# Gathering the weighted sums of all eight key heads in one PSUM bank

### What does this kernel compute?

```python
def attention(q, k, v):                       # B=16, S=128, E=256, QH=32, KVH=8, D=8, G=4
    qh = q.reshape(b, s, KVH, G, D).transpose(0, 2, 3, 1, 4)
    kh = k.reshape(b, s, KVH, D).transpose(0, 2, 1, 3)
    vh = v.reshape(b, s, KVH, D).transpose(0, 2, 1, 3)
    scores = einsum('bkgsd,bktd->bkgst', qh, kh) / sqrt(D)
    attn = softmax(scores, axis=-1)
    return einsum('bkgst,bktd->bkgsd', attn, vh).transpose(0, 3, 1, 2, 4).reshape(b, s, E)

def ffn(x, up, down, up_scale, down_scale, output_scale):
    hidden = relu(einsum('bsd,hd->bsh', x, sign(up)) * up_scale)
    return einsum('bsh,dh->bsd', hidden, sign(down)) * down_scale * output_scale

x = x + tanh(g_xattn[0]) * attention(layernorm(x), ctx, ctx)
x = x + tanh(g_ffn[0]) * ffn(layernorm(x), ...)
```

### What does the change do?

The value tile V of the key heads 4 to 7 gets its 8 value columns and the column of ones at 16 to 24 of its 32 columns, and zeros in 0 to 15; heads 0 to 3 keep theirs at 0 to 8. The sums of the second half are then added to those of the first in the same bank PO. One copy, four transposes and one reciprocal of 32 denominators per batch follow; the multiplication stays in two instructions. The copy is in slot 2, the transposes are in slot 4, the reciprocal in slot 6 and both multiplications in slot 7 of the step behind. Semaphore values are counted per batch where they were counted per half.

```diff
--- before.py
+++ after.py
@@ -70,7 +70,7 @@
         MT = [sb(f"MT{i}", [32, 128], fp16) for i in range(2)]
         P = [sb(f"P{i}", [128, KVH, G * 128], fp32) for i in range(2)]
         OS = [sb(f"OS{i}", [128, G * 128], fp32) for i in range(2)]
-        RC = [sb(f"RC{i}", [128, G, 4], fp32) for i in range(2)]
+        RC = [sb(f"RC{i}", [128, G, 4, 2], fp32) for i in range(2)]
         AO = [sb(f"AO{i}", [128, 2, 4, G, D], fp32) for i in range(2)]
         ST1 = sb("ST1", [128, B, 6], fp32)
         MV1 = sb("MV1", [128, B, 2], fp32)
@@ -254,7 +254,7 @@
                     shift_rows(t, 1, par)
                 if has(tt, 1):
                     if tt == -1:
-                        sp.wait_ge(v_ready, 3)
+                        sp.wait_ge(v_ready, 7)
                     if tt is None or tt >= 1:
                         sp.wait_ge(pv_done, 2 * t)
                     sp.dma_start(V[nxt][:, :, :], VA[:, bass.ds(t + 1, 1), :].rearrange(
@@ -280,9 +280,12 @@
             nc.gpsimd.affine_select(out=IDF[:, :], in_=IDF[:, :], compare_op=ALU.not_equal, fill=1.0, base=0,
                                     pattern=[[-1, 128]], channel_multiplier=1).then_inc(ident, 1)
             nc.gpsimd.memset(HALF[:, :], -0.5).then_inc(x1_ready, 1)
-            va = VA[:, :, :].rearrange("p b (j c) -> p (b j) c", c=32)
-            nc.gpsimd.memset(va[:, :, D:D + 1], 1.0).then_inc(v_ready, 1)
-            nc.gpsimd.memset(va[:, :, D + 1:32], 0.0).then_inc(v_ready, 1)
+            va = [VA[:, :, s * 128:s * 128 + 128].rearrange("p b (j c) -> p b j c", c=32) for s in range(2)]
+            nc.gpsimd.memset(va[0][:, :, :, D:D + 1], 1.0).then_inc(v_ready, 1)
+            nc.gpsimd.memset(va[1][:, :, :, 16 + D:17 + D], 1.0).then_inc(v_ready, 1)
+            nc.gpsimd.memset(va[0][:, :, :, D + 1:32], 0.0).then_inc(v_ready, 1)
+            nc.gpsimd.memset(va[1][:, :, :, 0:16], 0.0).then_inc(v_ready, 1)
+            nc.gpsimd.memset(va[1][:, :, :, 17 + D:32], 0.0).then_inc(v_ready, 1)
 
             def inverse_roots(n):
 
@@ -307,7 +310,7 @@
                     pool.wait_ge(ve2_ready, 1)
                     nc.gpsimd.tensor_tensor(RS2[:, :], VE2[:, :], HALF[:, 0:GB], ALU.pow).then_inc(rs2_ready, 1)
                 if has(tt, -1):
-                    pool.wait_ge(ao_ready, 2 * t)
+                    pool.wait_ge(ao_ready, t)
                     xb = X[:, bass.ds(t - 1, 1), :].rearrange("p o f -> p (o f)")
                     nc.gpsimd.tensor_tensor(xb, xb, AO[1 - par][:, :, :, :, :].rearrange("p h c g d -> p (h c g d)"),
                                             ALU.add).then_inc(x1_ready, 1)
@@ -342,8 +345,11 @@
                 act.wait_ge(ld_ctx[0], 16)
                 act.wait_ge(ld_ctx[1], 16)
                 act.wait_ge(tx_ready, 1)
-                nc.scalar.mul(VA[:, :, :].rearrange("p b (j c) -> p (b j) c", c=32)[:, :, 0:D],
-                              CTX[:, :, :].rearrange("p b (j d) -> p (b j) d", d=D), TX[:, 0:1]).then_inc(v_ready, 1)
+                for s in range(2):
+                    nc.scalar.mul(
+                        VA[:, :, s * 128:s * 128 + 128].rearrange("p b (j c) -> p b j c", c=32)[:, :, :, 16 * s:16 * s + D],
+                        CTX[:, :, s * 32:s * 32 + 32].rearrange("p b (j d) -> p b j d", d=D),
+                        TX[:, 0:1]).then_inc(v_ready, 1)
 
             def keys_out(i):
 
@@ -437,9 +443,7 @@
                         nc.scalar.copy(UT[:, 0, :], SBANK[0][:, 0:1024]).then_inc(wt_act, 1)
                     if c == 2 and has(tt, -1):
                         act.wait_ge(pv_done, 2 * t)
-                        if tt != 1:
-                            act.wait_ge(otr_done, 2 * t - 2)
-                        nc.scalar.copy(OS[1][:, :], PO[:, :]).then_inc(os_ready, 1)
+                        nc.scalar.copy(OS[1 - par][:, :], PO[:, :]).then_inc(os_ready, 1)
                     if tt in (0, 1) and c in (1, 4):
                         sign(1, 2 * tt + c // 4)
                     if tt == B - 2 and c == 1:
@@ -466,11 +470,6 @@
                             act.wait_ge(t_done, NC * t + 4)
                         nc.scalar.copy(QT[par][:, 0:2, :].rearrange("p a n -> p (a n)"),
                                        PQh[:, 0:1024]).then_inc(qt_ready[0], 1)
-                    if c == 5 and has(tt, 0):
-                        act.wait_ge(pv_done, 2 * t + 1)
-                        if tt is None or tt >= 1:
-                            act.wait_ge(otr_done, 2 * t - 1)
-                        nc.scalar.copy(OS[0][:, :], PO[:, :]).then_inc(os_ready, 1)
                 if tt == HEAD[-1]:
                     act.wait_ge(nb_ready, len(STAT))
             steps(act, step)
@@ -663,21 +662,23 @@
                 nc.vector.tensor_copy(QT[par][:, 2 * r:2 * r + 2, :].rearrange("p a n -> p (a n)"),
                                       PQh[:, 0:1024]).then_inc(qt_ready[r], 1)
 
-            by_head = PX[:, :].rearrange("p (g c r) -> p g c r", g=G, c=4)
-
-            def reciprocals(b, hf):
-
-                dve.wait_ge(otr_done, 2 * b + hf + 1)
-                nc.vector.reciprocal(RC[hf][:, :, :], by_head[:, :, :, D]).then_inc(rc_ready, 1)
-
-            def normalise(b, hf, par, old):
-                dve.wait_ge(rc_ready, 2 * b + hf + 1)
+            by_head = PX[:, :].rearrange("p (g c s r) -> p g c s r", g=G, c=4, s=2)
+
+            def reciprocals(b, par):
+
+                dve.wait_ge(otr_done, b + 1)
+                nc.vector.reciprocal(RC[par][:, :, :, :], by_head[:, :, :, :, D]).then_inc(rc_ready, 1)
+
+            def normalise(b, par, old):
+                dve.wait_ge(rc_ready, b + 1)
                 if old:
                     dve.wait_ge(x1_ready, b)
-                nc.vector.tensor_tensor(
-                    AO[par][:, hf, :, :, :].rearrange("p c g d -> p g c d"), by_head[:, :, :, 0:D],
-                    RC[hf][:, :, :].rearrange("p g (c o) -> p g c o", o=1).to_broadcast([128, G, 4, D]),
-                    ALU.mult).then_inc(ao_ready, 1)
+                for s in range(2):
+                    last = nc.vector.tensor_tensor(
+                        AO[par][:, s, :, :, :].rearrange("p c g d -> p g c d"), by_head[:, :, :, s, 0:D],
+                        RC[par][:, :, :, s:s + 1].to_broadcast([128, G, 4, D]),
+                        ALU.mult)
+                last.then_inc(ao_ready, 1)
 
             def step(t, par, tt):
                 nxt = 1 - par
@@ -693,20 +694,16 @@
                         shift_out(t, 1, tt == 0)
                     if c == 3 and has(tt, 1):
                         shift_high(t + 1, 0, nxt, tt == -1)
-                    if c == 3 and has(tt, -1):
-                        reciprocals(t - 1, 0)
                     if c == 3 and has(tt, 1):
                         shift_low(t + 1, 0, nxt)
-                    if c == 4 and has(tt, -1):
-                        normalise(t - 1, 0, nxt, tt is None or tt >= 3)
                     if c == 5 and has(tt, 1):
                         shift_out(t + 1, 0, tt == -1)
-                    if c == 7 and has(tt, -1):
-                        reciprocals(t - 1, 1)
+                    if c == 6 and has(tt, -1):
+                        reciprocals(t - 1, nxt)
                     if c == 7 and has(tt, 1):
                         shift_high(t + 1, 1, nxt, False)
                     if c == 7 and has(tt, -1):
-                        normalise(t - 1, 1, nxt, False)
+                        normalise(t - 1, nxt, tt is None or tt >= 3)
                     if c == 7 and has(tt, 1):
                         shift_low(t + 1, 1, nxt)
                     if tt == -1 and c == 0:
@@ -840,13 +837,13 @@
 
                 for c in range(4):
                     last = nc.tensor.matmul(PO[32 * c:32 * c + 32, :], V[par][:, 4 * hf + c, :],
-                                            P[par][:, 4 * hf + c, :], start=True, stop=True)
+                                            P[par][:, 4 * hf + c, :], start=hf == 0, stop=hf == 1)
                 last.then_inc(pv_done, 1)
 
-            def queries_back(b, hf):
-                pe.wait_ge(os_ready, 2 * b + hf + 1)
+            def queries_back(b, par):
+                pe.wait_ge(os_ready, b + 1)
                 for g in range(G):
-                    last = nc.tensor.transpose(PX[:, g * 128:(g + 1) * 128], OS[hf][:, g * 128:(g + 1) * 128], IDF[:, :])
+                    last = nc.tensor.transpose(PX[:, g * 128:(g + 1) * 128], OS[par][:, g * 128:(g + 1) * 128], IDF[:, :])
                 last.then_inc(otr_done, 1)
 
             def shift_back(b, hf):
@@ -936,25 +933,21 @@
                     if c == 0 and has(tt, 1):
                         pe.wait_ge(qt_ready[0], t + 2)
                         stack(t + 1, 1)
-                    if c == 2 and has(tt, -1):
+                    if c == 4 and has(tt, -1):
                         if tt != 1:
-                            pe.wait_ge(ao_ready, 2 * t - 2)
```

(13 more changed lines are left out.)

### What does the profiler show before the change?

The page is one execution under the profiler, slowest core; times in us unless marked ns, Lnnn a source line. Parts: engine busy times, 40 slices in busy tenths (PEclk is TensorE's granted clock), DMA queues, the critical chain, the costliest instruction groups (busy, mean ns, idle before and its releaser), DMA issues.

```text
span 239.8 us, 5987 instructions
## 1 busy us (share of the span) xinstructions
PE 206.2 (86%) x1882; PEld 122.3 (51%) x1882; DVE 194.8 (81%) x499; ACT 179.7 (75%) x313; POOL 52.2 (22%) x51
## 2 busy tenths in 40 slices
PE   0828997719999999999999999989999999899992
PEld 0826664314545554545455545543466567466561
DVE  7598689806998999999989999999487987969535
ACT  2165599907999999999999999878677475683870
POOL 5053112041233123312331233111130020020000
PEclk9975559968999999999999999999999999999997
DMA  2988020101021202110111022000000200200202
GB/s 66 243 276 316 1 68 26 46 1 44 27 70 48 67 25 67 66 47 25 67 62 51 25 67 68 24 24 4 0 4 0 87 4 0 88 0 0 88 3 88
DMA packets 17501, 13.68 MB, mean 57 GB/s; under 512 B 5840, under 2 KB 17232, under 8 KB 17488
## 3 DMA queue, kind: packets, MB, share of 16 engines
q1 hardware_dynamic: 15872, 13.37, 17.2%
q10 hardware_dynamic: 1616, 0.14, 0.5%
HBM read 4.86 MB, written 2.10 MB: 29 GB/s over the span
## 4 chain that ended last, share of the span: by engine, by line
PE 31%; DVE 30%; issue 24%; POOL 5%; DMA 5%; ACT 2%; DVEq 2%; SPq 0%; ACTq 0%; POOLq 0%
DVE NM L633 11%; PE PO L842 6%; PE PT L1019 4%; DMA CTX<-in_ctx 4%; PE PS L901 4%; PE PS L828 4%; PE PQ L819 3%; DVE QT L663 3%; DVE YS L776 2%; POOL QS L299 2%; DVE HP L628 2%; PE PT L836 2%; DVE RC L671 2%; PE PO L1019 2%; PE PX L1019 2%
## 5 line engine op out<-in xcount | busy, mean ns | idle before, releaser
L633 DVE TENSOR_REDUCE NM<-PS 128x4 f32<-128x512 f32 x128 | 86.5, 679 | 17.8 <-PE PS L828 16.5
L408 ACT ACTIVATE P<-PT 128x512 f32<-128x512 f32 x128 | 74.5, 607 | 3.6 <-PE PT L836 2.8
L836 PE MATMUL PT<-QT,KTT 64*128 64x512 f16 x128 | 49.7, 391 | 1.6 <-ACT P L408 1.3
L828 PE MATMUL PS<-KTS,QT 64*128 64x128 bf16 x512 | 47.6, 227 | 2.5 <-DVE NM L633 1.0
L828 PEld LDWEIGHTS PS<-KTS,QT 64*128 64x128 f16 x512 | 28.7, 97 | 37.8 <-DVE NM L633 26.6
L299 POOL TENSOR_TENSOR QS<-Q,QS 128x768 f16<-128x768 f32 x16 | 26.3, 1641 | 43.4 <-ACT QS L414 36.4
L842 PE MATMUL PO<-P,V 128*32 128x512 f32 x256 | 35.0, 619 | 0.0
L628 DVE TENSOR_TENSOR HP<-HF,HP 128x512 f16<-128x512 f32 x32 | 22.4, 702 | 12.3 <-ACT HP L378 12.1
L369 ACT ACTIVATE HF<-PS,UN 128x512 f32<-128x512 f32 x24 | 16.5, 688 | 18.2 <-PE PS L901 16.1
L819 PE MATMUL PQ<-IDH,QS 128*128 128x128 f16 x256 | 21.9, 234 | 6.5 <-POOL QS L299 6.5
L312 POOL TENSOR_TENSOR X<-X,AO 128x256 f32 (+1 forms) x16 | 11.6, 726 | 66.7 <-DVE AO L677 66.7
(11 more groups left out here) (107 smaller groups left out, 291.3 us busy)
## 6 DMA issues: line engine op xcount, KB each, us to landing
X<-in_x SPq DMA_DIRECT2D x4, 512.0 KB, 7.5
KTS<-KTA SPq DMA_DIRECT2D x16, 128.0 KB, 2.0
KTT<-KTA SPq DMA_DIRECT2D x16, 128.0 KB, 2.0
V<-VA SPq DMA_DIRECT2D x16, 128.0 KB, 2.0
out<-X SPq DMA_DIRECT2D x16, 128.0 KB, 1.7
UW<-in_L_ffn_up_weight SPq DMA_DIRECT2D x1, 1024.0 KB, 6.0
DW<-in_L_ffn_down_weight SPq DMA_DIRECT2D x1, 1024.0 KB, 9.7
QT<-MT SPq DMA_DIRECT2D x32, 8.0 KB
```

The lines of the kernel that those rows point to most:

```text
L408: nc.scalar.activation(P[par][:, c, :], PT_[c % 2][:, :], ACT.Exp, scale=SCALE).then_inc(exp_done, 1)
L633: nc.vector.tensor_reduce(NM[par][:, c // 4, c % 2, c // 2 % 2, :], PS_[c % 2][:, :].rearrange("p (g t) -> p g t", g=G), AX.X, ALU.max, ne ...
L828: last = nc.tensor.matmul(PS_[c % 2][:, g * 128:(g + 1) * 128], QT[par][rows, c // 2, g * 128:(g + 1) * 128], KTS[par][rows, c // 2, :], s ...
L836: nc.tensor.matmul(PT_[c % 2][:, :], KTT[par][rows, c // 2, :], QT[par][rows, c // 2, :], start=True, stop=True).then_inc(t_done, 1)
```

### How long did it take before?

| | |
|---|---|
| median of 3 runs | 240.13 us (239.18 to 240.5) |
| profiled execution | span 239.8 us |
| TensorE busy | 206.2 us (86%) |
| VectorE busy | 194.8 us (81%) |
| ScalarE busy | 179.7 us (75%) |
| GpSimd busy | 52.2 us (22%) |
| chain that ended last | PE 31%, DVE 30%, issue 24%, POOL 5%, DMA 5% |

### What did the forecast say?

The prediction saw no leading engine in the attention loop, with TensorE, VectorE and ScalarE about equally busy. It took 0.45 us off each of 14 steps, 6.3 us: 240.1 - 6.3 = 233.8 us, range 230.3 to 238.0.

### Did it help?

Run time went up by 0.97%.

| | before | changed |
|---|---|---|
| median, measured together, 10 runs each | 239.34 us (238.48 to 241.18) | 241.45 us (240.5 to 243.79) |
| ratio | | 1.0097 (95% interval 1.0064 to 1.0131) |
| span of the profiled execution | 239.8 us | 239.3 us |
| one attention step, mean of ten | 7.965 us | 8.189 us |

The kernel became about 1% slower: 2.1 us between the medians, 2.3 us by the ratio. The two spans stand the other way round because TensorE was granted different clocks in the first 60 us of the two profiled executions. From 20 to 30 us the granted clock was 0.50 in that of before, the lower of the two levels (1.2 and 2.4 GHz), and 0.83 on average in that of the changed kernel; in the 10 us ahead of this TensorE was busy 4.8 and 4.0 us. The attention steps ran at a granted clock of 1.00, the upper level, in both, so they are compared by themselves.

A forecast was written before the change was run, and what follows sets the result against it.

The forecast's parts named there:

- No engine leads, so less work on all three shortens the step: Attention loop: TensorE, VectorE and ScalarE busy 97.9, 97.5 and 97.5 of 104 us; cutting all three shortens the 7.96 us step.
- The sizes removed: Per attention step: one ScalarE copy, 0.59 us; one VectorE reciprocal, 0.25 us or somewhat less; four TensorE transposes, 0.66 us.
- VectorE's stall at GpSimd shrinks: Scaling of the shifts, 0.70 us, waits for GpSimd's subtraction; 0.59 us less on ScalarE can bring that forward.
- The four transposes fit into 0.47 us in which TensorE was idle, so they cost nearly nothing: Ahead of the transpose of the shifts: the four remaining transposes fill TensorE's 0.47 us idle time, most costing nothing.
- 0.45 us less per step, 6.3 us in all: Attention loop: about 0.6 us removed, dependences keep some, the extra multiply 0.2; expected 0.45 us per step over 14 steps.
- The second multiply delays the other shift: Second half of the step: the second multiply stands ahead of the shift's low part; the extra multiply costs 0.2 us.
- The way to a slower kernel: Transposes wait for the copy, hold back shifts and queries; multiply delays other shift: 0.35 us per step, 245 us; slower 0.07.
- Nothing at the start or the end: Outside the steps: two additional clears and the split multiply of the values cost only tenths of a microsecond.

### Why was the prediction wrong?

The main cause: the change kept four transposes per batch and put them into slot 4, at the head of a stretch that TensorE bounds, and it put both multiplies into slot 7, between the two parts of the shift. The shift is what the row maxima become: VectorE forms a high and a low part in slots 3 and 7, and TensorE transposes them. In the mean of ten steps the way to the shift of slot 3 became 0.49 us shorter (4.17 to 3.68 us). But this shift then waited 0.65 us for TensorE instead of 0.05, and the way from its transpose to the shift of slot 7 became 0.11 us longer. A step of the attention went from 7.965 to 8.189 us, and the kernel from 239.34 to 241.45 us (ratio 1.0097). With the same reduced work, but the transposes in slot 2 of the next step and the multiplies in slot 4, a step took 7.744 us and the kernel 237.14.

Point by point:

- **No engine leads, so less work on all three shortens the step.** Per step the busy times fell by 0.44 us on ScalarE, 0.17 on VectorE and 0.06 on TensorE, and the step became longer. Three nearly full engines are no evidence that each piece of work lies on the path. In the kernel before, three of the four transposes of slot 2 could be left out for nothing (7.960 against 7.965 us per step), while the same three in slot 6 were worth 0.16 us. The change removed four of each and added four in slot 4, where leaving three out is worth 0.33 us. The prediction took 0.66 us off TensorE's work per step; on the path it was a trade of cheap places for a dear one.
- **The sizes removed.** The copy was right (0.583 us). The reciprocal was not: one of 32 elements takes 0.348 us, two of 16 took 0.247 each, so 0.15 us went and not 0.25.
- **VectorE's stall at GpSimd shrinks.** This was right. Over ten steps VectorE's scalings of the shifts (two per step) took 7.4 us before and 4.0 after. The stalled one ends with GpSimd's subtraction in both kernels, at 117.93 and 117.91 us before, at 116.54 and 116.51 after, and within 0.04 us of it in each of the ten steps. The Trainium skill, in "SBUF — State Buffer", section "Who interferes with whom", describes ports that VectorE and GpSimd share and that one instruction can hold alone until its end, and it has `tensor_scalar` among the operations that can contend. The traces agree with this; no run took GpSimd's instruction away.
- **The four transposes fit into 0.47 us in which TensorE was idle, so they cost nearly nothing.** This is the step that failed. The idle time stood just before the transpose of the shifts, and it existed because VectorE was stalled and delivered the shift late. The prediction spent it twice: once as a stall that goes away, once as room for the transposes. When the stall went, the room went too. The shift was ready at 116.74 us in the changed kernel. TensorE, which keeps the order of the program, began the four transposes at 116.81 and the shift's own only at 117.37. In the mean of ten steps the shift waited 0.65 us for TensorE, before the change 0.05. ScalarE's copy, which the four need, ended at 116.67 and held them by 0.1 us at most: that is the gap in which TensorE stood still ahead of them. The transposes were dear at their full length: with one instead of four the wait is 0.32 us and the step 0.33 us shorter.
- **0.45 us less per step, 6.3 us in all.** It was 0.224 us more. The prediction's own terms don't give 0.45 either: 0.6 us removed, less 0.2 for the extra multiply, leaves 0.4 at most, before the dependences keep their share. With one transpose instead of four and nothing else different, the changed kernel takes 7.861 us per step and 237.98 us in all.
- **The second multiply delays the other shift.** The prediction priced this at 0.2 us, and it was real: the way from the transpose of the shift of slot 3 to the low part of slot 7 took 0.11 us more, and with the reciprocal and the multiplies one slot earlier a step takes 8.063 us, 0.13 less, and the kernel 239.65 us, level with before. VectorE had the time there, idle 0.44 us before the maximum of slot 6.
- **The way to a slower kernel.** The prediction named it (the transposes hold back what follows, the multiply delays the shift), at 0.35 us per step, and gave slower a chance of 0.07. The mechanism was the right one, at 0.224 us net. The order at the head of the stretch is not the whole of it: with the four transposes behind those of the shift and the queries, the shift waited 0.05 us again but a step still took 8.038 us, 0.15 less. The other 0.45 us of the wait came back as a longer way from there to the shift of slot 7, since the scores and the sums now stood behind the transposes. The 0.13 and 0.15 us of the two separate cures must not be added; no kernel had both.
- **Nothing at the start or the end.** From the last cast of the queries to the end of the span it is 92.6 us in both kernels. In executions with a like clock at the start (granted 0.83, 0.83 and 0.83 in the three stretches of 10 us from 10 to 40 us, against 0.81, 0.85 and 0.83) the cast of the second step, ahead of the first sums that come back, began at 40.70 us in the changed kernel and at 40.65 us in the kernel before with three transposes of slot 6 left out. So the additional clears cost nothing that can be seen.

What stays open: how much each part (the place of the transposes, the place of the multiplies, the up to 0.1 us behind the copy) gives when all are mended but one.

### What carries over to other kernels?

Idle time in front of an instruction is room only as long as what causes it stays. When a change shortens the wait and fills the gap as well, take the gap as zero. And where every engine is 94% busy, price removed work by its slot: follow the chain of waits through one period, or leave the piece out in each place and time that, before taking its duration off the step. Work merged from two places keeps one of them; see to it that it is the one where the engine waits.

### What did the runs show of the hardware?

TensorE's mean granted clock over the span was not the same from execution to execution of one kernel, and the total went with it: the ten runs of the changed kernel lay at 240.5 to 242.1 us with a mean granted clock of 0.956 to 0.969, and at 243.0 to 243.8 us with 0.940 to 0.942. In the two traces compared here the stretches at a lower clock lie mostly in the first 60 us. A single pair of spans, 239.8 and 239.3 us here, would have given the wrong sign.

A scaling on VectorE of 16 elements per partition, 0.13 us where GpSimd was idle, took up to 1.00 us in the kernel before (started at 61.19 us) when a GpSimd instruction of 1.64 us was under way.
